# A fused LayerNorm, banded softmax aggregation and ternary feed-forward kernel: paced loads, norms one tile further ahead, the feed-forward one tile later, and unread products on TensorE in the first tiles

**Profile.** How to read it: one execution, slowest core, us unless ns; L and a number is a source line. 1 busy time by engine, 2 the same in 40 slices (tenths; PEclk the granted TensorE clock), 3 DMA queues, 4 the chain that set the end, 5 groups by cost and what they waited for, 6 DMA issues and landing times.

```text
span 217.9 us, 4496 instructions; the slowest of 8 cores (208.7 to 217.9 us)
## 1 busy us (share of the span) xinstructions
PE 148.9 (68%) x1410; PEld 86.7 (40%) x1410; DVE 137.3 (63%) x229; ACT 126.3 (58%) x134; POOL 102.1 (47%) x161
## 2 busy tenths in 40 slices
PE   0015765006635768089889899898898999899692
PEld 0012322005234354045555555555555564554240
DVE  1304788800750654999887987978878777576222
ACT  0095366204517479947786787867867666665400
POOL 5115233400060374007865856758658666755600
PEclk9999988755665576658999999999999999999889
DMA  5899999994976702021553743735526425432204
GB/s 170 188 311 344 397 297 339 340 301 108 279 244 173 187 26 72 0 51 73 170 177 89 218 154 102 217 107 152 192 74 193 138 81 171 159 135 96 101 9 183
DMA packets 13626, 37.15 MB, mean 171 GB/s; under 512 B 1985, under 2 KB 4034, under 8 KB 13090
## 3 DMA queue, kind: packets, MB, share of 16 engines
q1 hardware_dynamic: 10546, 23.29, 34.1%
q10 hardware_dynamic: 3056, 13.57, 19.9%
HBM read 21.56 MB, written 11.22 MB: 150 GB/s over the span
## 4 chain that ended last, share of the span: by engine, by line
PE 41%; DMA 25%; ACT 16%; issue 8%; DVE 3%; SPq 2%; POOLq 1%; ACTq 1%; POOL 1%; DVEq 0%
PE ps_ff L631 24%; DMA stage<-wn 9%; DMA stage<-zero 6%; ACT xn L478 6%; PE ps_bt L592 5%; DMA wlf<-wl 5%; DMA bn<-stage 4%; PE ps_t L618 4%; ACT wtern L553 4%; ACT xn2T L513 3%; PE ps_pa L608 3%; PE ps_t L566 3%; PE ps_wp L578 2%; ACT xn L506 2%; ACT bts L500 1%
## 5 line engine op out<-in xcount | busy, mean ns | idle before, releaser
L631 PE MATMUL ps_ff<-wtern,xn2T 128*128 128x512 bf16 x256 | 63.5, 396 | 0.0
L500 ACT COPY bts<-ps_bt 128x1024 bf16<-128x1024 bf16 x32 | 32.2, 1007 | 40.9 <-PE ps_bt L592 40.8
L297 POOL TENSOR_TENSOR xs<-xs,biasb 128x1024 f32<-128x1024 f32 x16 | 37.9, 2367 | 18.8 <-DMA biasb<-bias 10.8
L578 PE MATMUL ps_wp<-wlb,xnT 128*128 128x496 bf16 x128 | 38.3, 455 | 6.5 <-ACT xnT L485 4.2
L389 DVE TENSOR_TENSOR xs<-ps_ff,xs 128x512 f32<-128x512 f32 x32 | 22.1, 691 | 29.1 <-PE ps_ff L631 29.1
L592 PE MATMUL ps_bt<-ident,bn 128*128 128x128 bf16 x256 | 23.8, 243 | 18.0 <-DMA bn<-stage 16.8
L631 PEld LDWEIGHTS ps_ff<-wtern,xn2T 128*128 128x128 bf16 x256 | 25.0, 102 | 26.0 <-issue 4.2
L592 PEld LDWEIGHTS ps_bt<-ident,bn 128*128 128x128 bf16 x256 | 22.1, 152 | 26.0 <-issue 22.7
L566 PE MATMUL ps_t<-ident,xn 128*128 128x128 bf16 x128 | 12.5, 256 | 28.9 <-ACT xn L478 28.9
L348 DVE TENSOR_TENSOR xs<-ps_pa,xs 128x1024 f32<-128x1024 f32 x16 | 19.1, 1194 | 12.5 <-PE ps_pa L608 12.5
L478 ACT ACTIVATE xn<-xs,nm,rs 128x1024 bf16<-128x1024 f32 x16 | 19.8, 1239 | 6.5 <-POOL nm L268 5.6
(11 more groups left out here) (46 smaller groups left out, 202.3 us busy)
## 6 DMA issues: line engine op xcount, KB each, us to landing
out<-xs SPq DMA_DIRECT2D x16, 512.0 KB, 3.1
bn<-stage SPq DMA_DIRECT2D x32, 192.0 KB, 3.6
wtf<-wt ACTq DMA_DIRECT2D x4, 1024.0 KB, 25.3
xs<-x ACTq DMA_DIRECT2D x2, 2048.0 KB, 17.5
xhs<-xn SPq DMA_DIRECT2D x31, 128.0 KB, 3.2
xs<-x ACTq DMA_DIRECT2D x4, 512.0 KB, 22.3
wlf<-wl ACTq DMA_DIRECT2D x4, 496.0 KB, 10.2
stage<-wn SPq DMA_DIRECT2D x16, 124.0 KB, 1.7
```

What stands on the lines that cost most here:

```text
L297: gpsimd.tensor_tensor(xs_t(i), xs_t(i), biasb[:], ALU.add).then_inc(s_ba, 1)
L500: scalar.copy(bts[:, o:o + 1024], ps_bt[:]).then_inc(s_ge, 1)
L578: mm = tensor.matmul(ps_wp[:, 0:F], xnT[:, o + cc * 128:o + (cc + 1) * 128], wlb[:, cc * F:(cc + 1) * F], start=(cc == 0), stop=(cc == NC8 ...
L631: mm = tensor.matmul(ps_ff[hf][:], xn2T[:, o + cc * 128:o + (cc + 1) * 128], wtern[:, cc * C + 512 * hf:cc * C + 512 * hf + 512], start=(c ...
```

**Starting point.**

| what | value |
|---|---|
| time, median of 3 runs | 217.82 us (217.78 to 218.36) |
| the profiled execution: its own time | 219.52 us |
| span of the profiled core (core 3, the slowest) | 217.9 us |
| spans of the 8 cores | 208.7 to 217.9 us |
| busy share of the span: TensorE, VectorE, ScalarE, GpSimd | 68%, 63%, 58%, 47% |
| 40 to 50 us: TensorE busy, granted clock, DMA share | 0.00 us of 10, 0.56, 1.00 |
| 60 to 70 us: TensorE busy, granted clock, DMA share | 5.17 us of 10, 0.58, 0.69 |
| 80 to 90 us: ScalarE busy, granted clock, DMA share | 9.49 us of 10, 0.78, 0.19 |
| 150 to 170 us: TensorE, VectorE, ScalarE busy, granted clock, DMA share | 18.41, 15.45, 14.97 us of 20, 1.00, 0.45 |
| 147.03, 155.89, 164.60 us | starts of `ACT xn L478` (first norm) in three successive steps of the chain of waits |

**Computes.**

```python
def attn(x, w_lin):                       # x (4, 4096, 1024), 16 heads, 31 taps, 64 channels a head
    w = einsum('btc,fc->btf', x, w_lin).reshape(B, T, 16, 31)
    w = softmax(w, axis=-1)
    # out[t, h] = sum over k of w[t, h, k] * x[t - 30 + k, h]
    ...

def ffn(x, weight, alpha, bias):
    delta = 0.7 * mean(abs(weight))
    w = where(weight > delta, 1, where(weight < -delta, -1, 0))
    return einsum('bsd,od->bso', x, w * alpha) + bias

x = x + attn(layernorm(x), w_lin)
x = x + ffn(layernorm(x), weight, alpha, bias)
```

**Change tried.** The loads of w_lin move from the queue of ScalarE to that of SyncE, behind x tiles 0 and 1. Each tile of x has its own load and semaphore; tiles 3 to 7 and the four pieces of the feed-forward weight are issued by ScalarE one after the other as its steps pass, and tiles 8 to 15 by SyncE in steps 3 to 10. The first norm runs two tiles ahead and its statistics three ahead (seven buffers in place of six). In steps up to 7 SyncE issues the shift of the normed rows and the write to DRAM before the read back. The feed-forward lags by 7 tiles, so there are 23 steps in place of 22, and the ternary weights are made in steps 5 and 6, four eighths in each. TensorE runs 48 products of 128 x 128 before the first transposes, 16 behind them, and 16 behind the transposes of steps 0 to 5; they write to a PSUM bank that nothing reads until the first feed-forward product overwrites it.

```diff
--- before.py
+++ after.py
@@ -32,15 +32,15 @@
 
 
 LT = 1
-LN = 1
-LS = 2
+LN = 2
+LS = 3
 LB = 3
 LX = LB + 1
 LA = LX + 1
-LF = 6
+LF = 7
 NI = NT + LF
 
-NX1 = 6
+NX1 = 7
 NBN = 3
 NXT2 = LF - LX
 NSM = 4
@@ -114,8 +114,7 @@
     def sem(name):
         return stack.enter_context(nc.semaphore(name))
 
-    s_x = [sem(f"xl{i}") for i in range(6)]
-    s_xq = [sem(f"xq{i}") for i in range(3)]
+    s_x = [sem(f"xl{i}") for i in range(NT)]
     s_halo = sem("halo")
     s_wl = [sem(f"wl{i}") for i in range(4)]
     s_wt = [sem(f"wt{i}") for i in range(4)]
@@ -183,9 +182,16 @@
     def _(sync):
         sync.dma_start(xh[32:64, :], halo_d[:]).then_inc(s_halo, 16)
 
-        sync.dma_start(xs_t(0), x_d[0:128, :]).then_inc(s_x[0], 16)
+        def load_x(i):
+            sync.dma_start(xs_t(i), x_d[i * 128:(i + 1) * 128, :]).then_inc(s_x[i], 16)
+
+        load_x(0)
+        load_x(1)
+        for q in range(4):
+            sync.dma_start(wlf[:, 2 * q * F:2 * (q + 1) * F],
+                           wl_d[:, 2 * q * F:2 * (q + 1) * F]).then_inc(s_wl[q], 16)
         sync.dma_start(alphab[:], bass.AP(alpha_d, 0, [[0, 128], [1, 1]])).then_inc(s_al_ld, 16)
-        sync.dma_start(xs_t(1), x_d[128:256, :]).then_inc(s_x[1], 16)
+        load_x(2)
 
         def half_shift(i):
             sync.wait_ge(s_n1, i + 1)
@@ -224,19 +230,31 @@
             sync.wait_ge(s_out, 2 * i + 2)
             sync.dma_start(out_d[i * 128:(i + 1) * 128, :], xs_t(i)).then_inc(s_od[i % 4], 16)
 
-        half_shift(0)
 
         sync.wait_ge(s_zb, 1)
         sync.dma_start(bass.AP(stage_d, BOFF + F, [[NSTG * SROW, 128], [SROW, NSTG], [1, SROW - F]]),
                        bass.AP(zero, 0, [[SROW - F, 128], [0, NSTG], [1, SROW - F]])).then_inc(s_zd, 16)
         sync.dma_start(bass.AP(stage_d, 0, [[BOFF, 1], [1, BOFF]]), zero[0:1, 0:BOFF]).then_inc(s_zd, 16)
+        half_shift(0)
+        half_shift(1)
         for n in range(NI):
-            if 0 <= n - 2 < NT:
-                stage_read(n - 2)
-            if n + LN < NT:
-                half_shift(n + LN)
-            if 0 <= n - 1 < NT:
-                stage_write(n - 1)
+
+            if n <= LF:
+                if n + LN < NT:
+                    half_shift(n + LN)
+                if 0 <= n - 1 < NT:
+                    stage_write(n - 1)
+                if 0 <= n - 2 < NT:
+                    stage_read(n - 2)
+            else:
+                if 0 <= n - 2 < NT:
+                    stage_read(n - 2)
+                if n + LN < NT:
+                    half_shift(n + LN)
+                if 0 <= n - 1 < NT:
+                    stage_write(n - 1)
+            if n >= 3 and n + 5 < NT:
+                load_x(n + 5)
             if n == 4:
                 sync.dma_start(biasb[:], bass.AP(bias_d, 0, [[0, 128], [1, C]])).then_inc(s_ba_ld, 16)
             if 0 <= n - LF < NT:
@@ -306,6 +324,7 @@
         gpsimd.wait_ge(s_al_ld, 16)
         gpsimd.tensor_scalar(nalpha[:], alphab[:], -1.0, None, ALU.mult)
         gpsimd.drain()
+        ln1(3)
         for n in range(NI):
             if 0 <= n - LA < NT:
                 bias_add(n - LA)
@@ -329,8 +348,7 @@
             if k == 0:
                 vector.wait_ge(s_halo, 16)
             else:
-                t = k - 1
-                vector.wait_ge(s_x[t] if t < 6 else s_xq[0 if t < 8 else t // 4 - 1], 16)
+                vector.wait_ge(s_x[k - 1], 16)
             p, a, _ = stats1_in(k)
             vector.bn_stats(st1[p, 12 * k:12 * k + 6], a)
 
@@ -396,6 +414,9 @@
         for q in range(0, NC8, 2):
             vector.wait_ge(s_wl[q // 2], 16)
             vector.tensor_copy(wlb[:, q * F:(q + 1) * F], wlf[:, q * F:(q + 1) * F]).then_inc(s_cast, 1)
+        stats1_a(3)
+        stats1_b(3)
+        aggr1(3)
         for n in range(NI):
             if 0 <= n - LX < NT:
                 residual(n - LX)
@@ -435,8 +456,8 @@
                                      ALU.add).then_inc(s_abst, 1)
                 vector.wait_ge(s_tot, 1)
                 vector.tensor_scalar(dlt[:, 0:1], ps_ff[0][:, 0:1], 0.7 / (C * C), None, ALU.mult).then_inc(s_dlt, 1)
-            if n == 5:
-                for q in range(NC8):
+            if n in (5, 6):
+                for q in range(4 * (n - 5), 4 * (n - 5) + 4):
 
                     vector.wait_ge(s_sg, q + 1)
                     wt_q = wtern[:, q * C:(q + 1) * C]
@@ -445,30 +466,12 @@
 
     @block.scalar
     def _(scalar):
-        def load_wl(q):
-            scalar.dma_start(wlf[:, 2 * q * F:2 * (q + 1) * F],
-                             wl_d[:, 2 * q * F:2 * (q + 1) * F]).then_inc(s_wl[q], 16)
-
         def load_wt(q):
             scalar.dma_start(wtf[:, 2 * q * C:2 * (q + 1) * C],
                              wt_d[:, 2 * q * C:2 * (q + 1) * C]).then_inc(s_wt[q], 16)
 
         def load_x(i):
             scalar.dma_start(xs_t(i), x_d[i * 128:(i + 1) * 128, :]).then_inc(s_x[i], 16)
-
-        def load_xs(i, m, signal):
-
-            scalar.dma_start(bass.AP(xs, i * C, [[NT * C, 128], [C, m], [1, C]]),
-                             bass.AP(x_d, i * 128 * C, [[C, 128], [128 * C, m], [1, C]])
-                             ).then_inc(signal, 16)
-
-
-
-        for q in range(4):
-            load_wl(q)
-        for q in range(4):
-            load_x(q + 2)
-            load_wt(q)
 
         def norm1(i):
             scalar.wait_ge(s_ln1, i + 2)
@@ -516,11 +519,15 @@
         scalar.activation(xhs[32:64, 0:C], xh[32:64, :], ACT.Identity, bias=nm1[32:64, 0:1],
                           scale=rs1[32:64, 0:1]).then_inc(s_n1h, 1)
         norm1(0)
+        evac_t1(0)
+        norm1(1)
         for q in range(1, NC8, 2):
             scalar.wait_ge(s_wl[q // 2], 16)
             scalar.copy(wlb[:, q * F:(q + 1) * F], wlf[:, q * F:(q + 1) * F]).then_inc(s_casta, 1)
-        load_xs(6, 2, s_xq[0])
-        evac_t1(0)
+
+        load_x(3)
+        load_wt(0)
+        load_x(4)
         for n in range(NI):
             if n + LN < NT:
                 norm1(n + LN)
@@ -536,8 +543,9 @@
                 exps(n)
             if 0 <= n - LX < NT:
                 evac_t2(n - LX)
-            if n in (1, 3):
-                load_xs(8 if n == 1 else 12, 4, s_xq[1 if n == 1 else 2])
+            if n < 3:
+                load_wt(n + 1)
+                load_x(n + 5)
             if 1 <= n <= 4:
                 q = 2 * (n - 1) + 1
                 scalar.wait_ge(s_wt[q // 2], 16)
@@ -633,7 +641,14 @@
                                    start=(cc == 0), stop=(cc == NC8 - 1))
             mm.then_inc(s_ff, 1)
 
+        def keep_busy(m):
+
+            for _ in range(m):
+                tensor.matmul(ps_ff[1][:, 0:128], ident[:], ident[:], start=True, stop=True)
+
+        keep_busy(48)
         transposes1(0)
+        keep_busy(16)
         for n in range(NI):
             if n < NT:
                 project(n)
@@ -641,6 +656,8 @@
                 band_transposes(n - LB, 0)
             if n + LT < NT:
                 transposes1(n + LT)
+            if n < LF - 1:
+                keep_busy(16)
             if 0 <= n - LF < NT:
                 feed_forward(n - LF, 0)
             if 0 <= n - LB < NT:
```

**Outcome.** New time over old: 1.013, so slower.

The changed kernel took 220.87 us (220.58 to 221.33), against 217.80 us before: a ratio of 1.013, with a 95% interval of 1.009 to 1.017. It is slower by 1.3%, where a gain of 8% was forecast. The profiled execution took 221.33 us. The traces are of one execution each. The one before was an execution of 219.52 us, 1.7 us above its median, so the spans of the slowest cores differ by 1.8 us (217.9 and 219.7) where the medians differ by 3.1 us.

The account below looks back on a forecast made before the run. The prediction took transfers to bound the kernel up to 63 us, then slow steps 3 to 6, steady steps and a tail. It summed 217.8 - 22 - 3 + 4.2 = 197, plus 4 for colliding transfers: 201 us, between 193 and 212.

Parts of the forecast that it names:

- the 22 us: Start of step 7: forecast at about 80 us in place of near 102 us, 22 us earlier.
- The sum: Whole kernel: 217.8 - 22 - 3 + 4.2 = 197 us, plus 4 us for colliding transfers, 201 us.
- The first bands 19 us earlier: Slow start: paced x loads bring the first bands near 44 us in place of 63 us.
- Steps 3 to 6 at 9 us each: Behind the first bands: about 9 us a step, 36 us for 39, as ScalarE's eight passes are spread, not removed.
- The 39 us: Time given to steps 3 to 6 of the kernel before, at a granted clock of 0.54 to 0.78.
- Steps 7 and 8 taken for steady ones: From step 7 on, steady steps of 8.7 us, shortened by about 0.3 us each in steps 7 to 15.
- The steady steps: Steps 7 to 15: norm two tiles ahead cuts TensorE's wait by about 0.3 us each, 3 us together.
- The tail: Behind the last transposes: three tiles of feed-forward product in place of two, 12.6 us for 8.37, 4.2 us more.
- The unread products: TensorE: about 1 us per step at full clock, 2 us at half; may raise the clock, but nothing counted for it.
- The way to slower that was named: Late transfers, half clock, steps 3 to 6 stretched to 11 us, longer tail: 225 us; chance of slower 0.06.

**Why the prediction was wrong.**

**The main cause.** The kernel got 1.3% slower because three parts of the change cost more than its others won. In steps up to 7 SyncE issues the read back of tile n-2's band behind the write of tile n-1's softmax weights: with the old order put back alone the kernel took 214.6 us in place of about 220.9 us, a ratio to the kernel before of 0.987 in place of 1.013. The ternary weights are made in two steps in place of one: with that undone alone it took 215.5 us (0.990). And the feed-forward lags by seven tiles: with the other two undone (ratio 0.969), going back to six brought 213.1 us to 208.5 us on the same chip. With all three undone the rest of the change is a gain of 4.8% (0.952, interval 0.945 to 0.958).

**The step that failed: the 22 us.** The sum rested on step 7 beginning at 80 us in place of 102 us, 22 us earlier, with steady steps behind it. On the slowest core step 7 began at 92.8 us, 9.1 us earlier: 1.75 us up to the first bands and 7.4 us from there to step 7. And steps 7 and 8 gave back 12.2 us, a cost that the sum doesn't have. The next four paragraphs take this apart.

**The first bands 19 us earlier: a misread row.** The prediction put the first bands before at 63 us, since the chain of waits has a read back that ends there, and expected them at about 44 us. That read was tile 1's, in step 4. TensorE's timeline of the kernel before has tile 0's bands 13 us earlier:

```profile
50.30 1.05 PE L592 MATMUL ps_bt<-ident,bn 128*128 128x128 bf16 x8 [12.31 <-DMA bn<-stage]
...
63.15 1.05 PE L592 MATMUL ps_bt<-ident,bn 128*128 128x128 bf16 x8 [4.46 <-DMA bn<-stage]
```

And the 63 us are of a late core: on six of the eight cores the second tile's bands came at 56.7 to 58.8 us. In the changed kernel tile 0's bands came at 48.55 us, 1.75 us earlier, and that is all that the new order of loads brought up to there. The write of the first softmax weights was forecast at 3 to 5 us and still took 9.80 us against 10.58 us; the read back behind it took 6.60 us. The weights and the tiles that are loaded in the first four steps keep the DMA engines full up to about 40 us: their share is 1.02 from 30 to 40 us, as before it was 1.00. The move of w_lin from ScalarE's queue to SyncE's, part of this, did not shorten the write either; no run made it alone. The Trainium skill says the same in "DMA: Bandwidth & Descriptors", section "Issuing engines are not separate DMA queues": transfers interleave on the same 16 engines whoever starts them, and only the time to issue is saved. The trace agrees as far as it goes, with 9.80 us for the write.

**Steps 3 to 6 at 9 us each: wrong.** The 39 us that the prediction gave to steps 3 to 6 before ran from the second tile's bands, in step 4. From the first bands to step 7 the kernel before took 51.6 us, 19.6 us of it in step 6, and the changed kernel 44.2 us, 11 us a step. The prediction also judged the split of the ternary weights by ScalarE's sum, eight passes in either case. What counts is the chain. In a step with ternary work it runs: four signs on ScalarE, the ternary pieces on VectorE, the residual, statistics, second norm, transposes, their copy, and then the next four signs. The signs of steps 5 and 6 began at 78.56 and 93.96 us in the trace, 15.4 us apart, of which the ternary work itself is some 6 us; the rest is the latency of the tile that is held back. Done in one step, the ternary work makes one step of 20 us, and the latency is paid once: that kernel took 215.5 us.

**The order of the queue: not looked at.** The prediction named writes and reads only as transfers that would land sooner. It did not ask what SyncE waits for ahead of each issue. Behind the write, the read of tile 5 was issued at 107.68 us, since the write of tile 6 waits for GpSimd, which waits for VectorE's statistics, which wait for the ternary pieces. With the read first it went out at 91.78 us. TensorE's waits for the band fell from 15.0 us in four to 8.0 us in one. So a late ternary piece delays, through the write, a read of data that was ready: with the read first it was issued 15.9 us earlier.

**Steps 7 and 8 taken for steady ones: 15.2 and 14.5 us.** The prediction gave them 8.7 us less 0.3 us each. On the median core of the two traced executions the lead at step 7 was only 5.3 us, and at step 9 that core was 5.9 us behind.

**The steady steps: right in kind, too small.** The forecast was 0.3 us off each step through the norm two tiles ahead, 3 us together. It was 0.8 us: the distance between two steps fell from 8.76 to 7.95 us, 4.9 us over steps 9 to 14. From 119 to 172 us TensorE waited for the first norm six times before, 3.9 us in all; in these steps of the changed kernel it waited for nothing. Without the unread products the distance is the same, 7.95 us, so they aren't the cause.

**The tail: right.** 4.2 us more were forecast for a third tile of the feed-forward product behind the last transposes. The trace shows 12.06 us for 8.37 us and 3.6 us more from step 15 to the end. With the other two costs undone, a lag of six tiles was 4.5 us faster than one of seven.

**The unread products: right to count nothing.** They are 14.4 us of TensorE, and without them the changed kernel took 220.1 us (ratio 1.012, interval 1.006 to 1.019), which can't be told from the 1.013 with them. They raised the clock: on the slowest core the granted clock from 40 to 100 us is 0.74 with them and 0.63 without, over the eight cores 0.70 and 0.65 in the mean. In those steps transfers, ScalarE and VectorE mostly end last, and no gain in time came of it. The Trainium skill, "TensorE: Matmul & The Clock Gate", section "Loop structure matters more than you think", holds that a long wait for DMA in the loop lets TensorE's clock drop. The traces agree: TensorE had nothing to do from 40 to 50 us before, and the granted clock, 1.00 from 20 to 30 us, was 0.56 there.

**The way to slower that was named** (transfers as late as before, the clock at half, and unread products and ScalarE stretching steps 3 to 6 to 11 us) had the late transfers right, and the 11 us too, though these were less than before and not more (44.2 us from the first bands to step 7, for 51.6 us). Its causes were wrong: what was stretched were steps 7 and 8, by the order of the work, and without the unread products, at a clock of 0.63 in place of 0.74, the time was the same.

What stays open: how the 4.8% that are left divide between paced loads, the norm two tiles ahead and the unread products. The traces say only where they lie. With all three costs undone the slowest core's span is 207.2 us, 10.7 us under the 217.9 us before: 4.2 us up to step 7, 6.5 us in the eight steps from 7 to 14, and nothing in the tail. Part of the 4.2 us may be the late second band of the slowest core before. No run took the loads or the norm's lead alone, and none moved the load of the bias (7.17 us on the changed kernel's chain from 63.87 us).

**What to carry to other kernels.**

On an engine or queue that works in order, ask of every issue what the ones ahead of it wait for: a read whose data is ready belongs ahead of a write whose data is not. Splitting a block of work over two steps of a pipeline saved nothing here, since each half delayed the same dependent chain and its latency was paid twice. And a stage that lags one tile more leaves one more tile of its work behind the last input, so its price can be read from the tail of the trace beforehand. When a row of the chain is taken for "the first" of something, check on the engine's timeline which tile it is, and on the other cores whether it is like that everywhere.

**What the runs showed of the hardware.**

Added to the kernel before, the unread products took no time and seemed to win a little: 216.0 us against 218.0 us, ratio 0.993 (0.989 to 0.996), with a granted clock from 40 to 90 us of 0.67 to 0.71 on the eight cores in place of 0.61 to 0.70. In the changed kernel, where they raised the mean clock from 0.65 to 0.70 (40 to 100 us), no gain is seen: ratio 1.013 with them and 1.012 without. So here the granted clock of a stretch did not tell what the stretch costs; the chain of waits did.

The same program is not equally late on all cores. In the traced execution of the kernel before, the second tile's bands came at 56.7 to 58.8 us on six cores, with spans of 208.7 to 213.6 us, and at 62.4 and 63.2 us on the other two, with spans of 216.3 and 217.9 us. With the unread products added they came at 55.7 to 58.9 us on all eight, and the spans were 209.6 to 213.8 us. So between these two executions the whole difference lies in the two late cores. Whether the products prevent the late read back, or it only did not happen in that execution, was not followed up.
